# Layer-norm means of the recurrent part: narrow column-tiled sums, a copy, and spreading matmuls

### What does this kernel compute?

```python
def _ln(x, w, b):
    m = jnp.mean(x, axis=-1, keepdims=True)
    v = jnp.mean((x - m) ** 2, axis=-1, keepdims=True)
    return (x - m) * jax.lax.rsqrt(v + EPS) * w + b

xa = _ln(x, ln1_w, ln1_b)
sx = shifted(xa) - xa                     # the token before, less this one
...                                       # token-dependent mixing, k, v, r, g, decay w
out = einsum('bhs,bhst->bht', r_l, faaaa * a + s); s = a + w_l[..., None] * s   # scan over tokens
...                                       # group norm, gate
x = x + y * g @ Wo.T
xc = _ln(x, ln2_w, ln2_b)
...                                       # feed-forward with fWk, fWr, fWv
```

### What does the change do?

A mean is now made in three steps. `r_mean` sums into 32-row column tiles of 128 x 112, one tile for each sequence; the new `r_mean_copy` on ScalarE copies these from PSUM to an SBUF tile `mean`; the new `r_mean_wide` spreads them to 128 x 448 in a second bank with the selection matrices that `r_wide` uses. `r_cen` waits for the third step. The planner has three pieces of work with estimates of 0.8, 0.2 and 0.8 us where it had one of 3.1 us. All nine norms of the recurrent part take this way; the later norms of L3 are untouched.

```diff
     def norm(tag, x_ready):
...
-        mean = work("PE", 3.1, "r_mean", tag, after=x_ready, bank=True)
+        sums = work("PE", 0.8, "r_mean", tag, after=x_ready, bank=True)
+        copied = work("ACT", 0.2, "r_mean_copy", tag, of=sums)
+        mean = work("PE", 0.8, "r_mean_wide", tag, after=[copied], bank=True)
         cen = chain([work("DVE", 0.62, "r_cen", tag, ct, after=free, of=mean) for ct in range(CT)])
...
             def r_mean(tag, bank):
-                claim(bank, (CEN, (tag, CT - 1)))
+                hf = 0 if tag == FIRST_L3 else tag[2]
+                claim(bank, (MEAN_SB, (tag,)))
                 for ct in range(CT):
                     q.wait_ge(*X_SET.at(x_source(tag), ct))
-                    m = e.matmul(norm_stat(tag, bank), ones[:, :], norm_place(tag)[0][ct], start=ct == 0, stop=ct == CT - 1)
+                    for s in range(HB):
+                        m = e.matmul(ps[part(s), bank, 0:L], ones[:, 0:32], x[:, ct, hf, s * L:(s + 1) * L], start=ct == 0, stop=ct == CT - 1)
                 m.then_inc(*MEAN.mark(tag))
+
+            def r_mean_wide(tag, bank):
+                q.wait_ge(*MEAN_SB.at(tag))
+                claim(bank, (CEN, (tag, CT - 1)))
+                for s in range(HB):
+                    m = e.matmul(ps[:, bank, s * L:(s + 1) * L], widen[:, s, :], mean[:, :], start=True, stop=True)
+                m.then_inc(*MEAN_WIDE.mark(tag))
...
+            def r_mean_copy(tag, bank):
+                q.wait_ge(*MEAN.at(tag))
+                n = RNORMS.index(tag)
+                if n:
+                    q.wait_ge(*MEAN_WIDE.at(RNORMS[n - 1]))
+                e.activation(mean[:, :], ps[:, bank, 0:L], ACT.Copy).then_inc(*MEAN_SB.mark(tag))
...
             def r_cen(tag, ct, bank):
                 src, cen, _ = norm_place(tag)
-                q.wait_ge(*MEAN.at(tag))
+                q.wait_ge(*MEAN_WIDE.at(tag))
```

More of the change, by code:

```diff
@@ L613 @@
 SCORES = number(piece[1:4] for piece in PLAN if piece[0] == "score")
+RNORMS = [piece[1] for piece in PLAN if piece[0] == "r_mean_copy"]
 NORMS = [piece[1] for piece in PLAN if piece[0] in ("norm_b", "r_std")]
@@ L648, in build @@
         WIDE, WIDEY = event("inverse_spread"), event("y_inverse_spread")
+        MEAN_WIDE = event("mean_spread")
         TILE = event("key_value_product")
@@ L656, in build @@
         SQ, STD, AFF = event("squared"), event("std"), event("affine")
+        MEAN_SB = event("mean_copied")
         PICK = event("pick_ready")
@@ L691, in build @@
         std = sb(ctx, "std", [P, L])
+        mean = sb(ctx, "mean", [P, L])
         widen = sb(ctx, "widen", [P, HB, P])
@@ L1226, in barrier @@
                 barrier_waits(q, place)
-            does = {f.__name__: f for f in (linear, linear_by_input, score0, turn0, weigh0, norm_a, norm_m, norm_b, norm_c, r_product, r_mean,
+            does = {f.__name__: f for f in (linear, linear_by_input, score0, turn0, weigh0, norm_a, norm_m, norm_b, norm_c, r_product, r_mean, r_mean_wide,
                                             r_var, r_wide, r_widey, r_hidden, r_mix, r_dec_in, r_dec, r_own, r_spread, r_gather, r_centre, r_dev, value, key,
@@ L1555, in weigh @@
                     e.activation(q_pair[0][:, :, bb * L:(bb + 1) * L], o_raw, ACT.Copy).then_inc(*HI.mark("o", group, bb))
-            does = {f.__name__: f for f in (weights, linear, linear_by_input, score0, turn0, norm_a, norm_m, norm_b, norm_c, barrier, r_sq, r_std,
+            does = {f.__name__: f for f in (weights, linear, linear_by_input, score0, turn0, norm_a, norm_m, norm_b, norm_c, barrier, r_mean_copy, r_sq, r_std,
                                             r_state, r_aff, r_hi, r_take, r_tanh, r_tanh2, r_decay, r_start, r_centred, r_stdy, r_gn,
```

### What did one profiled run look like?

One profiled execution on the slowest core, in us unless ns is written; L12 is line 12 of the kernel. 1 busy time (PEld: TensorE's weight loads), 2 busy tenths in 40 slices (PEclk: granted clock), 3 DMA queues, 4 the chain that ended last, 5 costly groups with the idle time before them and its releaser, 6 DMA issues.

```text
span 3315.3 us, 37040 instructions
## 1 busy us (share of the span) xinstructions
PE 2979.5 (90%) x14360; PEld 2265.9 (68%) x14360; DVE 1800.8 (54%) x3488; ACT 1221.7 (37%) x2713; POOL 708.3 (21%) x308
## 2 busy tenths in 40 slices
PE   7877899897988599999989999798999998999979
PEld 4532344343344288888878889687888887888868
DVE  0123978769697244554555465454465455455444
ACT  1111232232323234443444444344354444444333
POOL 0012644524453102111101111021111210211101
PEclk9987799898999799999999999799999999999989
DMA  4310002011012101101101101131110100101111
GB/s 170 149 46 35 13 26 87 13 46 44 26 38 76 51 13 39 39 26 52 39 14 52 36 32 36 43 113 46 39 39 26 52 26 26 52 26 39 39 39 62
DMA packets 29630, 154.64 MB, mean 47 GB/s; under 512 B 5312, under 2 KB 10432, under 8 KB 13968
## 3 DMA queue, kind: packets, MB, share of 16 engines
q1 hardware_dynamic: 29456, 152.27, 13.2%
HBM read 150.29 MB, written 1.84 MB: 46 GB/s over the span
## 4 chain that ended last, share of the span: by engine, by line
PE 70%; DVE 15%; ACT 8%; issue 3%; DMA 2%; POOL 1%; SPq 0%; ACTq 0%; DVEq 0%; POOLq 0%
PE ps L959 12%; PE ps L1053 11%; PE ps L1165 5%; PE ps L1166 5%; PE ps L1167 5%; PE ps L1184 4%; PE ps L1182 4%; PE ps L1183 4%; PE ps L1219 3%; ACT w_hi L1261 3%; PE ps L972 3%; PE ps L1093 2%; DVE scratch L1834 2%; DVE buf L1747 2%; PE ps L1206 2%
## 5 line engine op out<-in xcount | busy, mean ns | idle before, releaser
L870 POOL TENSOR_TENSOR w_lo<-raw,w_hi 128x2048 fp32r<-128x2048 f32 (+1 forms) x80 | 331.7, 4146 | 1895.8 <-ACT w_hi L1261 1895.8
L1182 PE MATMUL ps<-ctx_hi,w_hi 128*128 128x376 f32 x1024 | 349.9, 342 | 3.3 <-DVE q_lo L1591 2.6
L1183 PE MATMUL ps<-ctx_lo,w_hi 128*128 128x376 f32 x1024 | 345.8, 338 | 0.0
L1184 PE MATMUL ps<-ctx_hi,w_lo 128*128 128x376 f32 x1024 | 345.4, 337 | 0.0
L1880 POOL TENSOR_TENSOR buf<-buf,r 128x896 f32<-128x896 f32 x128 | 276.2, 2163 | 237.0 <-DVE buf L1747 195.3
L1165 PE MATMUL ps<-w_hi,ctx_hi 128*128 128x512 f32 (+1 forms) x768 | 308.8, 402 | 8.7 <-DVE ctx_lo L870 4.9
L1166 PE MATMUL ps<-w_lo,ctx_hi 128*128 128x512 f32 (+1 forms) x768 | 304.7, 397 | 0.0
L1167 PE MATMUL ps<-w_hi,ctx_lo 128*128 128x512 f32 (+1 forms) x768 | 303.7, 395 | 0.0
L1532 ACT ACTIVATE scratch<-ps,soft 112x376 f32<-112x376 f32 x256 | 147.1, 574 | 406.3 <-DVE soft L1830 406.2
L1747 DVE TENSOR_TENSOR_SCAN buf<-w,ps 128x448 f32<-128x448 f32 x256 | 268.9, 1073 | 18.4 <-PE ps L1132 8.4
L1219 PE MATMUL ps<-pt,v_hi 128*128 128x224 f32 (+1 forms) x768 | 221.4, 323 | 63.1 <-DVE pt L870 63.1
(11 more groups left out here) (228 smaller groups left out, 6186.9 us busy)
## 6 DMA issues: line engine op xcount, KB each, us to landing
raw<-weights SPq DMA_DIRECT2D x80, 1024.0 KB, 4.8
plain<-weights SPq DMA_DIRECT2D x40, 1024.0 KB, 4.8
r<-ctxT SPq DMA_DIRECT2D x5, 752.0 KB, 6.1
r<-ctx_tok SPq DMA_DIRECT2D x4, 768.0 KB, 7.1
row_raw<-ctxT SPq DMA_DIRECT2D x16, 188.0 KB, 2.5
k<-ctxT SPq DMA_DIRECT2D x3, 752.0 KB, 9.7
w<-ctxT SPq DMA_DIRECT2D x3, 752.0 KB, 12.4
x<-xT SPq DMA_DIRECT2D x2, 896.0 KB, 12.4
```

The costliest lines, as they stand in the source:

```text
L870: return e.tensor_tensor(dst, src, hi.bitcast(F32), ALU.subtract)
L1182: e.matmul(ps[:, bank, 0:SP], hi, ctx_pair[0][:, bb, ct, :], start=ct == 0, stop=False)
L1183: e.matmul(ps[:, bank, 0:SP], hi, ctx_pair[1][:, bb, ct, :], start=False, stop=False)
L1184: m = e.matmul(ps[:, bank, 0:SP], lo, ctx_pair[0][:, bb, ct, :], start=False, stop=ct == CT - 1)
```

### How fast was the old version?

| | |
|---|---|
| median of 3 runs | 3319.87 us |
| profiled execution, its own time | 3317.11 us |
| its span in the profile | 3315.3 us |
| TensorE busy (PE) | 2979.5 us, 90% |
| VectorE busy (DVE) | 1800.8 us, 54% |
| ScalarE busy (ACT) | 1221.7 us, 37% |
| chain that ended last | PE 70%, DVE 15%, ACT 8%, issue 3% |
| mean granted TensorE clock | 0.94 |

### What happened to the run time?

Run time went down by 0.6%.

The kernel after takes 3300.57 us (median of 4 runs, 3298.12 to 3301.69) against 3320.21 us for the kernel before, measured beside it. The ratio is 0.994, with a 95% interval of 0.9923 to 0.9958: about 19.6 us or 0.6% faster.

What follows compares the result with a forecast made beforehand. The prediction took TensorE mostly to set the pace of the recurrent part. Five means on the chain at about 0.9 us plus some 40% of the rest made 6 to 7 us, so 3313 us, between 3304 and 3321.

Steps and rivals of the forecast that it cites:

- the sum over the means: Recurrent part: five of nine means on the chain save about 0.9 us each, the others some 40%; 6 to 7 us.
- the new order of the work: Planner reorders all recurrent work from its estimates; not priced, said to widen the range by several microseconds both ways.
- The prices of the three steps: Each recurrent mean: sums 0.97 us, ScalarE copy at most 0.35 without table load, spreading 1.15; TensorE 2.1 instead of 3.1.
- a norm that stands alone: Norm with nothing beside it: the wait goes from 3.26 to some 2.6 us, saving 0.6 us only.
- The rival that was stated: ScalarE some 2 us late at each mean's copy, TensorE standing at the spreading: 9 us more, 3329 us; slower, chance 0.1.

### Why was the prediction wrong in size?

The prediction said 3313 us, 6 to 7 us faster; measured were 3300.6 against 3320.2 us, 19.6 us faster. Two of its steps failed: the sum over the means, which is too high, and the new order of the work, which it left at nothing in the sum.

**The main cause of the measured gain is the order of the work, not the work.** The kernel's planner sorts the recurrent part by estimated durations; told 0.8, 0.2 and 0.8 us instead of 3.1 us for a mean, it put out another list. The old means in the new list take 3296.4 us, where the kernel before, measured beside it, took 3318.8: 22.4 us by the order alone. The new means in the old list take 3316.5: 2.3 us by the work alone, at the edge of what can be measured. The kernel before with nothing but the estimate changed, 2.2 us for 3.1, takes 3291.4 us, and the kernel after with estimates of 1.0, 0.3 and 1.1 us is back at 3312.2.

**The prices of the three steps were right.** It put 0.97 us for the sums, at most 0.35 for the copy and 1.15 for the spreading; the trace after has 0.97, 0.26 and 1.15 us, and no table load at the copy.

**The sum over the nine means was too high.** The prediction gave five means about 0.9 us each and the others 40% of that, 6 to 7 us in all. With the new means in the old order the nine together gave 2.3 us (ratio 0.9991, 0.9982 to 1.0001). TensorE's work did shrink by about the 9 us that the prediction had worked out, but in the profile of that kernel TensorE waits 4.4 us for the nine copies and 2.3 us for the last tiles of x inside the sums, which leaves 2.3 us. At 492 us, for example, a mean takes 2.50 us from the start of the sums to the end of the spreading, where the long one took 3.17: 0.7 us less, about what the prediction had worked out for a norm that stands alone (0.6 us) and then did not put into its sum.

In the new order the cheaper means gave nothing that can be seen (3300.6 us against 3296.4 with the old means). Two things seem to stand against them there. The last norm's copy itself stands in ScalarE's queue behind three splits, operations on weight blocks that are told of below: its squares begin 4.85 us after the start of the third split (1085.21 less 1080.36), where with the old means in the same order it is 1.82 us (1080.98 less 1079.16), which is 3.0 us lost. And the mean granted clock of TensorE is 0.939 or 0.940 with the new means and 0.944 with the old ones; why is open.

**The step that failed most is the one for the new order, and it is the one that counted.** The prediction said that the planner would order all work anew, that this could not be priced from the rows, and that it widens the range by several microseconds both ways. With the old means in the new list it was worth about 22 us (3318.8 to 3296.4), more than the whole width of the range. In the profiles the stretch from 160 us to the first product of the last layer block is 21.4 us shorter by it: TensorE is idle 14.2 us less and busy 7.2 us less, the second with the same instructions at a granted clock of 0.88 instead of 0.87. That the new list was the better one was luck, as far as the prediction goes: with estimates of 1.0, 0.3 and 1.1 us the same instructions take 3312.2 us. The direction came out as forecast, but for the most part not by the cheaper means that it was forecast from.

Where such a gain can lie, a trace of the kernel before could have shown. The chain of waits of the kernel before, 160 to 1100 us, ends with rounds like this:

```profile
1077.51 1.92 ACT w_hi L1261
1079.50 4.52 POOL w_lo L870
1084.08 4.80 DMA raw<-weights
1088.90 1.92 ACT w_hi L1261
```

A split rounds a weight block of the last layer block to its high part (`w_hi`), and GpSimd subtracts that from the block to get the low part. The chain runs through a split on ScalarE, a subtraction on GpSimd and a load of 1 MB, 11.4 us a round, three splits in all. Nothing of this uses TensorE, and its start depends on a norm of the next layer block, whose place in the list the planner is free to move. It moved: the first split began at 1077.5 us before and at 1057.3 after, 20.2 us sooner.

**What the order shortened, shown by runs.** In the kernel before the last recurrent norm waits behind those splits, and TensorE stood idle for 22.3 us for its squares; after the change it waits there for 9.3 and then 1.3 us, 11.7 us less. With the splits put into idle places of ScalarE instead, the kernel before takes 3301.4 us and the kernel after 3293.0: the distance between them shrinks from 19.6 to 8.4 us. With the splits put at the end of the list the two lie 3.9 us apart (3311.3 and 3307.4). So more than half of the gain, 11 to 16 us, was this wait. The runs of one kernel spread by 4 to 8 us here, so that the rest, 4 to 8 us, is known no better than that.

The rest comes with other parts of the new order. TensorE begins the feed-forward product of the second half in the first recurrent layer at 737.6 instead of 755.8 us, with fewer scans ahead of it. In the two kernels and the four that differ from them by means or estimates alone, the first split follows that product by 317.0 to 321.7 us, so that nearly all of the 20.2 us by which the splits come sooner is already there at this product. No run moved that place alone, so it is not shown to be the cause.

**The rival that was stated**, a copy that comes late while TensorE stands at the spreading product, does happen, once in earnest: 9.28 us at the last norm. In the middle of the recurrent part it was 0.38 us at the norm shown. It did not make the kernel slower, since the splits held ScalarE up for longer in the kernel before.

### What carries over to other kernels?

Where a list is sorted by estimated durations, a change of one operation is two changes, its cost and the list, and they must be timed apart: keep the old list with the new work, and the new list with the old work. Estimates nearer to the trace need not give the better list; here they gave 3312.2 us against 3300.6. And look in an in-order queue for operations that wait for loads, such as the three splits, 11.4 us apart: whatever stands behind them inherits that wait, and putting each into idle time gave the kernel before 16.4 us without any change of the work (3301.4 against 3317.9 us).

### What did the runs show of the hardware?

A subtraction of two SBUF operands on VectorE, 128x448, stood still while GpSimd did a large subtraction. In the kernel before with the splits put into idle places, VectorE's timeline has

```profile
1093.78 0.62 DVE L1687 TENSOR_TENSOR sx<-xa 128x448 f32<-128x448 f32 x1
...
1095.03 4.92 DVE L1687 TENSOR_TENSOR sx<-xa 128x448 f32<-128x448 f32 x1
```

and GpSimd's

```profile
1094.68 4.79 POOL L877 TENSOR_TENSOR w_lo<-raw,w_hi 128x2048 fp32r<-128x2048 f32 x1 [31.32 <-ACT w_hi L1268]
```

The same operation took 0.62 and 4.92 us; the long one begins 0.35 us after GpSimd's and ends 0.48 us after it. This made TensorE's wait ahead of the product that follows 11.70 us instead of 7.40, 4.3 us of what the move had won. Beside GpSimd's next subtraction in the same trace, from 1129.50 us for 4.51 us, VectorE's timeline has

```profile
1130.16 0.62 DVE L1791 TENSOR_TENSOR k<-k,ps 128x448 f32<-128x448 f32 x1 [27.10 <-PE ps L1060]
1130.82 3.68 DVE L1793 TENSOR_TENSOR x<-x,k 128x448 f32<-128x448 f32 x1
```

The operation with one operand in PSUM was not held up; the one with both in SBUF, 0.62 us elsewhere in the trace, ended 0.49 us after GpSimd's. The Trainium skill's page "SBUF — State Buffer", section "SBUF: two separate sides", says that VectorE and GpSimd share a port pair under an exclusive lock, which a VectorE operation with two SBUF inputs takes as well against a GpSimd operation that reads SBUF, and that the loser blocks for the whole instruction; the trace agrees, 4.92 us for 0.62.
